# The last tile of layer 1 in another PSUM bank, top layers as split products, and two products swapped on DVE

## What was changed

The last tile is summed in `out0`, so its first matmul waits for layer 0's last reads of that bank and not for the sum of the tile two before. `zA`'s part of the first top layer and the second top layer become three fp32r products each; ACT makes the rounded halves of `wtA`, `zA` and `wt2`, DVE the rests, and DVE makes both halves of `h1`. Slot 7 of the last tile goes through `zv` with DVE's subtraction instead of POOL's. In every tile but the last DVE multiplies slot 7 ahead of slot 6; ACT still rounds slot 6 first.

```diff
-GROUPS = [..., ("pool", [4, 5]), ("vec", [6]), ("pool", [7])]
+GROUPS = [..., ("pool", [4, 5]), ("pool", [7]), ("vec", [6])]
...
-        mlp1 = [out0[:, :], f0[:, :], zv[:, 0, :], zv[:, 1, :]]
+        mlp1 = [out1[:, 1, :], f0[:, :], zv[:, 0, :], zv[:, 1, :]]
+        def acc1(model):
+            return out0[:, :] if model == TILES - 1 else out1[:, model % 2, :]
...
 (POOL)
-                    for k in range(2, NP):
+                    for k in range(2, NP - (model == STEPS - 1)):
                         low(k)
...
 (ACT, after the last step)
-            high(TILES - 1, TILES - 1, 5)
-            for t in (TILES - 2, TILES - 1):
-                act.wait_ge(sum1_done, t)
-                sums1(t, t)
+            act.wait_ge(sum1_done, TILES - 2)
+            sums1(TILES - 2, TILES - 2)
+            act.wait_ge(mult1_done, GN * TILES)
+            act.wait_ge(prod1_done, C1 * (TILES - 1))
+            nc.scalar.activation(z1_hi[:, C1 - 1, :, :], zv[:, :, :], ACT.Copy).then_inc(hi_last_done, 1)
             act.wait_ge(m_in, 16 * 7)
+            nc.scalar.activation(wtA_hi, wtA[:, :], ACT.Copy).then_inc(top_hi_done, 1)
+            nc.scalar.activation(zA_hi, zA[:, :], ACT.Copy).then_inc(top_hi_done, 1)
+            nc.scalar.activation(wt2_hi, wt2[:, :, :], ACT.Copy).then_inc(top_hi_done, 1)
+            act.wait_ge(sum1_done, TILES - 1)
+            sums1(TILES - 1, TILES - 1)
...
 (DVE)
                 low(t, 0)
+                if model < STEPS - 1:
+                    mult1(t, mt, 4)
                 dve.wait_ge(lo_vec_done, NV * t + 1)
-                mult1(t, mt, 4)
                 mult1(t, mt, 5)
...
 (DVE, after the last step)
             low(TILES - 1, 1)
+            dve.wait_ge(lo_vec_done, NV * TILES)
+            nc.vector.tensor_tensor(zv[:, :, :].unsqueeze(1), s1[...slot 7...], f1[:, :, :].unsqueeze(1), ALU.mult).then_inc(mult1_done, 1)
+            dve.wait_ge(hi_last_done, 1)
+            nc.vector.tensor_tensor(z1_lo[:, C1 - 1, :, :], zv[:, :, :], z1_hi[:, C1 - 1, :, :].bitcast(F32),
+                                    ALU.subtract).then_inc(lo_last_done, 1)
+            for n, (lo, full, hi) in enumerate(((wtA_lo, wtA[:, :], wtA_hi), (zA_lo, zA[:, :], zA_hi), (wt2_lo, wt2[:, :, :], wt2_hi))):
+                dve.wait_ge(top_hi_done, n + 1)
+                nc.vector.tensor_tensor(lo, full, hi.bitcast(F32), ALU.subtract).then_inc(top_lo_done, 1)
+            for k in range(K1):
+                dve.wait_ge(h1_done, k + 1)
+                nc.vector.tensor_copy(h1_hi[:, k, :], h1[:, k, :]).then_inc(h1_hi_done, 1)
+                dve.wait_ge(h1_hi_done, k + 1)
+                nc.vector.tensor_tensor(h1_lo[:, k, :], h1[:, k, :], h1_hi[:, k, :].bitcast(F32), ALU.subtract).then_inc(h1_lo_done, 1)
...
 (TensorE)
-                if model > 1:
+                if model == TILES - 1:
+                    pe.wait_ge(hid_done, TILES)
+                    pe.wait_ge(sum0_done, TILES)
+                elif model > 1:
                     pe.wait_ge(sum1_done, t - 1)
...
                 for k in range(K1):
-                    nc.tensor.matmul(mlp1[k], wtA[:, k * P:(k + 1) * P], zA[:, :], start=True, stop=False)
+                    for n, (w, z) in enumerate([(wtA_hi, zA_hi), (wtA_lo, zA_hi), (wtA_hi, zA_lo)]):
+                        nc.tensor.matmul(mlp1[k], w[:, k * P:(k + 1) * P], z, start=(n == 0), stop=False)
...
-                    pe.wait_ge(h1_done, k + 1)
-                    last = nc.tensor.matmul(mlp2[j], wt2[:, k, j * P:(j + 1) * P], h1[:, k, :], start=(k == 0), stop=(k == K1 - 1))
+                    pe.wait_ge(h1_hi_done, k + 1)
+                    if j == 0 and k == 0:
+                        pe.wait_ge(top_lo_done, 3)
+                    for n, (w, z) in enumerate([(wt2_hi, h1_hi), (wt2_lo, h1_hi), (wt2_hi, h1_lo)]):
+                        if n == 2:
+                            pe.wait_ge(h1_lo_done, k + 1)
+                        last = nc.tensor.matmul(mlp2[j], w[:, k, j * P:(j + 1) * P], z[:, k, :], ...)
```

More of the change, by code:

```diff
@@ L28 @@
 FIRST = LAG + 2
-GROUPS = [("exact", [0]), ("pool", [1, 2]), ("vec", [3]), ("pool", [4, 5]), ("vec", [6]), ("pool", [7])]
+GROUPS = [("exact", [0]), ("pool", [1, 2]), ("vec", [3]), ("pool", [4, 5]), ("pool", [7]), ("vec", [6])]
 GN = len(GROUPS)
@@ L110, in dlrm_tower @@
         h2 = z_flat[:, K1 * B:(K1 + K2) * B].rearrange("p (k b) -> p k b", k=K2)
+        s0_flat = s0[:, :, :, :].rearrange("p a c n -> p (a c n)").bitcast(F32R)
+        wtA_hi, wtA_lo = s0_flat[:, 0:M1], s0_flat[:, M1:2 * M1]
+        zA_hi, zA_lo = s0_flat[:, 2 * M1:2 * M1 + B], s0_flat[:, 2 * M1 + B:2 * M1 + 2 * B]
+        top = 2 * M1 + 2 * B
+        wt2_hi = s0_flat[:, top:top + K1 * M2].rearrange("p (k m) -> p k m", k=K1)
+        wt2_lo = s0_flat[:, top + K1 * M2:top + 2 * K1 * M2].rearrange("p (k m) -> p k m", k=K1)
+        s1_flat = s1[:, (TILES - 2) % 2, :, :].rearrange("p c n -> p (c n)").bitcast(F32R)
+        h1_hi = s1_flat[:, 0:K1 * B].rearrange("p (k b) -> p k b", k=K1)
+        h1_lo = s1_flat[:, K1 * B:2 * K1 * B].rearrange("p (k b) -> p k b", k=K1)
         dense_sb = sb("dense_sb", [P, BG, ND])
@@ L181, in dlrm_tower @@
         sum1_done = sem("sum1_done")
+        hi_last_done = sem("hi_last_done")
+        lo_last_done = sem("lo_last_done")
+        top_hi_done = sem("top_hi_done")
+        top_lo_done = sem("top_lo_done")
+        h1_hi_done = sem("h1_hi_done")
+        h1_lo_done = sem("h1_lo_done")
         m1_done = sem("m1_done")
@@ L429, in sums1 @@
                 for r in range(TB):
-                    done = nc.scalar.activation(junk[:, 1, r, :], out1[:, model % 2, r * D:(r + 1) * D], ACT.Relu,
+                    done = nc.scalar.activation(junk[:, 1, r, :], acc1(model)[:, r * D:(r + 1) * D], ACT.Relu,
                                                 bias=b1_sb[:, :], accum_out=zB[:, bass.ds(t * TB + r, 1)])
@@ L436, in high @@
                 a, n = slots[0], len(slots)
-                act.wait_ge(mult1_done, GN * t + g + 1)
+                act.wait_ge(mult1_done, GN * t + g + 1 - (model == TILES - 1 and g == GN - 1))
                 if model > 0:
@@ L470, in body @@
                 if mt >= 1:
-                    high(t - 1, mt - 1, 5)
+                    high(t - 1, mt - 1, 4)
                 if not pair:
@@ L487, in body @@
                     high(t, mt, 3)
-                    high(t, mt, 4)
+                    high(t, mt, 5)
             steps(act, body)
-            high(TILES - 1, TILES - 1, 5)
-            for t in (TILES - 2, TILES - 1):
-                act.wait_ge(sum1_done, t)
-                sums1(t, t)
-            act.wait_ge(m_in, 16 * 7)
+            act.wait_ge(sum1_done, TILES - 2)
[3 more added lines that the diff above has]
+            nc.scalar.activation(z1_hi[:, C1 - 1, :, :], zv[:, :, :], ACT.Copy).then_inc(hi_last_done, 1)
+            act.wait_ge(m_in, 16 * 7)
+            act.wait_ge(zeroed, 2)
+            act.wait_ge(dense_done, 1)
+            nc.scalar.activation(wtA_hi, wtA[:, :], ACT.Copy).then_inc(top_hi_done, 1)
+            act.wait_ge(sum0_done, TILES)
+            nc.scalar.activation(zA_hi, zA[:, :], ACT.Copy).then_inc(top_hi_done, 1)
+            nc.scalar.activation(wt2_hi, wt2[:, :, :], ACT.Copy).then_inc(top_hi_done, 1)
+            act.wait_ge(sum1_done, TILES - 1)
+            sums1(TILES - 1, TILES - 1)
             for k in range(K1):
@@ L631, in _ @@
             low(TILES - 1, 1)
+            dve.wait_ge(lo_vec_done, NV * TILES)
+            nc.vector.tensor_tensor(zv[:, :, :].unsqueeze(1), s1[:, (TILES - 1) % 2, C1 - 1:C1, :].unsqueeze(2).broadcast_to([P, 1, 2, N]),
+                                    f1[:, :, :].unsqueeze(1), ALU.mult).then_inc(mult1_done, 1)
+            dve.wait_ge(hi_last_done, 1)
[9 more added lines that the diff above has]
+                nc.vector.tensor_tensor(h1_lo[:, k, :], h1[:, k, :], h1_hi[:, k, :].bitcast(F32), ALU.subtract).then_inc(h1_lo_done, 1)
         @block.tensor
@@ L682, in split @@
                     for n, (w, z) in enumerate(passes):
-                        last = nc.tensor.matmul(out1[:, model % 2, :], w[:, j, h, :], z[:, j, h, :],
+                        last = nc.tensor.matmul(acc1(model), w[:, j, h, :], z[:, j, h, :],
                                                 start=(j == 0 and h == 0 and n == 0), stop=(stop and h == 1 and n == 2))
@@ L700, in first1 @@
                     for h in range(2):
-                        last = nc.tensor.matmul(out1[:, model % 2, :], w1x[:, j, h, :], z1x[:, j, h, :],
+                        last = nc.tensor.matmul(acc1(model), w1x[:, j, h, :], z1x[:, j, h, :],
                                                 start=(j == 0 and h == 0), stop=False)
@@ L706, in top_of_zA @@
                 pe.wait_ge(m_in, 16 * 7)
-                pe.wait_ge(sum0_done, TILES)
+                pe.wait_ge(top_lo_done, 2)
                 for k in range(K1):
```

(10 more changed lines are left out.)

## The program it belongs to

```python
def _cin_layer(h, x0, W, b):
    bsz, H, d = h.shape
    M = x0.shape[1]
    z = jnp.einsum('bhd,bmd->bhmd', h, x0).reshape(bsz, H * M, d)
    out = jnp.einsum('bcd,oc->bod', z, W) + b[None, :, None]
    return jax.nn.relu(out)
out0 = _cin_layer(inputs, inputs, W0, b0)
half = LAYER_SIZE[0] // 2
next_hidden = out0[:, :half, :]
direct0 = out0[:, half:, :]
direct1 = _cin_layer(next_hidden, inputs, W1, b1)
result = jnp.concatenate([direct0, direct1], axis=1)
z = jnp.sum(result, axis=-1)
...
h = jnp.concatenate([z, dense_ctx], axis=1)
h = jnp.maximum(h @ W_top1 + b_top1, 0.0)
h = jnp.maximum(h @ W_top2 + b_top2, 0.0)
y = h @ W_top3
```

## Baseline

| what | before |
|---|---|
| time, median of 3 runs | 1024.37 us (1024.07 to 1024.64) |
| the profiled execution's own time | 1026.21 us |
| its span in the trace | 1024.4 us |
| PE busy | 995.0 us (97%) |
| DVE busy | 965.1 us (94%) |
| ACT busy | 937.7 us (92%) |
| POOL busy | 896.1 us (87%) |

### Its profile

The page is one execution under the profiler, slowest core; times in us unless marked ns, Lnnn a source line. Parts: engine busy times, 40 slices in busy tenths (PEclk is TensorE's granted clock), DMA queues, the critical chain, the costliest instruction groups (busy, mean ns, idle before and its releaser), DMA issues. The chain is left out here.

```text
span 1024.4 us, 17102 instructions
## 1 busy us (share of the span) xinstructions
PE 995.0 (97%) x3653; PEld 685.8 (67%) x3653; DVE 965.1 (94%) x790; ACT 937.7 (92%) x2673; POOL 896.1 (87%) x515
## 2 busy tenths in 40 slices
PE   4699999999999999999999999999999999999999
PEld 2266676677667667667667766766776676676674
DVE  4699999999999999999999999999999999999990
ACT  2589999999999999999999999999999999999993
POOL 5289999999999999999999999999999999997882
PEclk8899999999999999999999999999999999999999
DMA  7988889888889888888888878898788888888530
GB/s 241 367 264 272 275 313 325 280 288 281 279 283 318 312 276 286 276 295 283 325 305 260 299 258 295 309 322 291 273 289 269 289 318 310 279 292 290 185 77 1
DMA packets 101107, 282.98 MB, mean 276 GB/s; under 512 B 16369, under 2 KB 33521, under 8 KB 84578
## 3 DMA queue, kind: packets, MB, share of 16 engines
q1 hardware_dynamic: 96034, 278.55, 78.7%
q0 software_dynamic: 4096, 4.20, 1.6%
q10 hardware_dynamic: 960, 0.03, 0.1%
HBM read 241.31 MB, written 8.39 MB: 244 GB/s over the span
## 5 line engine op out<-in xcount | busy, mean ns | idle before, releaser
L355 POOL TENSOR_TENSOR z_lo<-z,z_hi 128x1024 fp32r<-128x1024 f32 x320 | 762.2, 2407 | 75.3 <-ACT z_hi L442 69.3
L683 PE MATMUL out<-z_hi,w_hi 128*128 128x512 f32 x960 | 395.5, 412 | 3.3 <-POOL z_lo L355 1.7
L683 PE MATMUL out<-z_hi,w_lo 128*128 128x512 f32 x960 | 379.5, 395 | 0.0
L683 PE MATMUL out<-z_lo,w_hi 128*128 128x512 f32 x960 | 379.5, 395 | 0.0
L577 DVE TENSOR_TENSOR z<-s,f 128x2048 f32<-128x2048 f32 (+1 forms) x192 | 369.8, 1926 | 1.0
L442 ACT ACTIVATE z_hi<-z 128x2048 fp32r<-128x2048 f32 (+1 forms) x192 | 311.9, 1640 | 3.5 <-DVE z L577 1.9
L667 PE MATMUL out<-z,w0x 128*128 128x512 f32 x512 | 234.9, 602 | 13.7 <-issue 8.2
L683 PEld LDWEIGHTS out<-z_hi,w_hi 128*128 128x128 f32 x960 | 180.5, 188 | 67.1 <-issue 15.1
L683 PEld LDWEIGHTS out<-z_hi,w_lo 128*128 128x128 f32 x960 | 180.6, 188 | 48.1 <-issue 7.7
L683 PEld LDWEIGHTS out<-z_lo,w_hi 128*128 128x128 f32 x960 | 180.4, 188 | 43.4
L577 DVE TENSOR_TENSOR zv<-s,f 128x1024 f32<-128x1024 f32 x160 | 196.6, 1229 | 5.7
(11 more groups left out here) (80 smaller groups left out, 433.3 us busy)
## 6 DMA issues: line engine op xcount, KB each, us to landing
s<-x_dram SPq DMA_DIRECT2D x128, 1024.0 KB, 8.1
s<-x_dram SPq DMA_DIRECT2D x128, 512.0 KB, 5.5
hid<-hid SPq DMA_DIRECT2D x126, 256.0 KB, 6.2
x<-x_dram SPq DMA_DIRECT2D x64, 256.0 KB, 3.8
x_dram<-emb SPq DMA_DIRECT2D x64, 128.0 KB, 3.4
x4p<-x_dram SPq DMA_DIRECT2D x124, 64.0 KB, 2.3
z4p<-x_dram SPq DMA_DIRECT2D x124, 64.0 KB, 2.2
emb<-in_tables,idx_now POOLq DMA_INDIRECT x120, 6.4
```

The costliest lines, as they stand in the source:

```text
L355: nc.gpsimd.tensor_tensor(z1_lo[:, s, :, :], z1[:, k, :, :], z1_hi[:, s, :, :].bitcast(F32), ALU.subtract).then_inc(lo_pool_done, 1)
L683: last = nc.tensor.matmul(out1[:, model % 2, :], w[:, j, h, :], z[:, j, h, :], start=(j == 0 and h == 0 and n == 0), stop=(stop and h == 1 ...
```

## Forecast, written ahead of the run

The prediction took TensorE to bound the loop, so only the end gains: 0.6 + 0.57 + 1.14 = 2.3 us less 0 to 0.9 us, about 1.9 us. It forecast 1022.5 us, 8 times in 10 between 1021.5 and 1023.5.

## On the chip

The kernel needs nearly the same time, 0.4% less.

| what | before | after |
|---|---|---|
| time, median of 5 runs | 1024.37 us (1024.03 to 1025.35) | 1020.18 us (1019.42 to 1020.75) |
| ratio, 95% interval | | 0.996 (0.9949 to 0.9971) |
| span of the profiled execution | 1024.4 us | 1018.6 us |

The change gains 4.2 us, a little over twice what was forecast. The two traces differ by 5.8 us, since the profiled execution of before, at 1026.21 us, was 1.84 us slower than its median, and that of after, at 1020.47 us, only 0.29 us. So the traces are compared stage by stage, not by their spans.

The account below looks back on a forecast made before the run.

Parts of the forecast that it names:

- in the loop TensorE bounds the kernel: In the loop, TensorE is busy 800.00 of 800.00 us, so swapping slots 6 and 7 gains nothing there.
- small gaps: On DVE in the loop: the swap can fill them but shortens no matmul, so no gain was expected.
- The end: Behind the last step: 0.6 + 0.57 + 1.14 us less 0 to 0.9 us, a gain of about 1.9 us.
- the last tile: Matmuls of the last tile, summed in out0, end at 1006.0 instead of 1006.6: gain 0.6 us.
- zA's part: First top layer: four products of zA, each split in three at 0.72 instead of 0.86 us, save 0.57 us.
- layer 2: Second top layer: eight split products save 1.14 us, less 0 to 0.9 us if DVE's last rest of h1 is late.
- wait for ACT's sums: Last tile's first matmul waits 1.57 us; most comes back waiting for POOL's subtractions for slots 4 and 5.
- The feared way to slower: Slot 6's product 0.1 us late per tile, reaching TensorE: 6.4 us more, 1028.9 us; chance of over 0.2% slower 0.05.

## Afterwards

### Why the prediction was wrong

- **The step that failed: "in the loop TensorE bounds the kernel", and so nothing was expected of the swap.** This was the main cause of the missed half. With the swap alone the kernel took 1022.81 us instead of 1025.04, and a pair of tiles, the loop's period, 30.044 us instead of 30.126. DVE, not TensorE, had bounded the loop, by 0.08 us a pair. The proof is the cost of a little more DVE work: a product of 0.13 us in each tile, which nothing reads, cost the kernel before 7.4 us, and lengthened a pair by 0.233 us, while in the kernel after it lengthened a pair by 0.061 us only, as the swap had left DVE room.
- **How the profile was misread.** "TensorE is busy in 800.00 of 800.00 us" was taken as the bound. But the ends of matmuls are modelled, and a stall of about 0.1 us per pair stayed inside "busy". DVE's 793.78 of 800 us was passed over as small gaps that the swap could fill to no effect. They were no room: the profile's list of waits had no line for DVE in the loop, and what was missing to 800 was gaps of 0.03 us behind operations that the next on the same engine waits for (1.25 us from start to start instead of 1.13). The list of waits did have TensorE's wait for POOL, 26 times in 800 us, once a pair, with 0.25 us each time; it was not weighed.
- **The swap's gain was capped by the next bound.** It took 0.24 us off DVE in a pair; only 0.08 us came through, since TensorE's own work takes 30.045 us: in the kernel after none of its split matmuls is held up in the loop, and DVE stands still about 0.17 us a pair instead. Over some 30 pairs that is 2.5 us by the trace, 2.2 us by the runs.
- **The end was right in sum, less in its terms, so the sum is in part luck.** Forecast were 1.9 us; the traces show 2.0 us, and with the old order of the slots put back the rest of the change was worth 1.7 us (1023.37 instead of 1025.04 us; by the interval 0.3 to 2.2 us). The terms, read from the traces and not timed one by one: the last tile gained 0.36 us, not 0.6, mostly as the 18 matmuls behind POOL's rest of slot 5 took 4.47 us instead of the estimated 4.3; zA's part gained 0.70 us, not 0.57, as three split products took 0.68 us and not 0.72; layer 2 gained 1.05 us, where 1.14 us less 0 to 0.9 us for DVE were forecast. DVE did cost something there: its copy took 0.43 us and not 0.69, but the last rest of `h1` was ready only at 1011.31 us, TensorE's weight load waited 0.43 us for it, and the matmuls' starts around it lay 0.3 us further apart in all than at their usual 0.23 us each. One term was missed: zB's part lost 0.17 us, because zA's shorter part no longer covers ACT's sums of the last tile, for which the weight load waited 0.32 us. That POOL would take back most of the wait for ACT's sums was foreseen and came so: its rests of slots 4 and 5 began 11.13 us behind the last tile's first product in both traces.
- **The feared way to slower did not come.** Slot 6's product came one place later, but ACT's copy of it never waited for it in the list of waits of the loop; in one tile read from the trace of after the product ended at 890.69 us and the copy began at 891.02.
- **What the wait costs.** A product that waits for the subtraction right before it on DVE starts 0.12 us later than one that does not, and with the extra product of 0.13 us in both kernels, where DVE bounds both, the swap took a pair from 30.359 to 30.106 us. The Trainium skill (VectorE: DVE Perf Modes, section "The DRAIN you can't avoid") has it that a semaphore between chained DVE operations costs nothing extra, as measured there on eight copies. By that rule, carried over to these products, the swap would be worth nothing. This case's runs do not agree with that.

### What to carry to other kernels

When two engines are both near 100%, look for the one that never waits: here the engine without a line in the list of waits was the bound, though its busy share was the lower one, and an engine that is "busy" throughout can still stall in small pieces at another's pace. A small extra operation on the suspected engine, in the kernel before and in the one after, tells them apart. Count instructions per fixed stretch, or measure the period between two marks, rather than busy time. On the bounding engine, try an independent operation between two where the second waits for the first.

### What the runs showed of the hardware that was not expected

A DVE addition of 128x64 with both operands in SBUF took 1.45 us (median over 64 tiles 1.446, from 0.22 to 2.34) beside POOL's subtractions, and ended 0.08 to 0.09 us behind one of them in every tile; a product of the same size and in the same place, with one operand in PSUM, took 0.21 us each time. The addition cost 80.8 us in 64 tiles. The Trainium skill (SBUF — State Buffer, section "Who interferes with whom") says that a DVE instruction with two SBUF inputs contends with a GpSimd instruction that reads SBUF; these runs agree. In this kernel each large DVE operation of the loop has one operand in PSUM, and the DVE work with two SBUF operands that the change adds (the rests of `wtA`, `zA`, `wt2` and `h1`) comes after POOL's last subtraction: those of 128x512 took 0.68 to 0.69 us.
